# Graph attention with a residual LayerNorm: row statistics on VectorE, and the last three groups finished one by one

## What was changed

For groups 0 to 12 GpSimd stops after the residual and signals VectorE; VectorE takes mean and variance of the four blocks with bn_stats and bn_aggr, in its loop body three units after the row's flush, and GpSimd then subtracts, scales and stores. The last three groups are finished on VectorE by a function that is called once for each: group 13 behind the last unit's masks, group 14 behind its row flush, group 15 behind the last column flush. GpSimd scales and stores group 13, and raises the variances of groups 14 and 15 to the power; VectorE scales these two and SyncE stores each by itself.

```diff
+    STATS_LAG = 3
 # SyncE
-            sp.wait_ge(last_step, LAST_STEPS)
-            sp.dma_start(out_rows[:, ON_POOL * GB:NB, :], res[:, ON_POOL * GB:NB, :]).then_inc(stored_last, 16)
-            sp.wait_ge(stored_last, 16)
+            for i in range(ON_POOL + 1, NG):
+                sp.wait_ge(last_step, LAST_READY * (NG - ON_POOL) + GB * (i - ON_POOL))
+                sp.dma_start(out_rows[:, i * GB:(i + 1) * GB, :], res[:, i * GB:(i + 1) * GB, :]).then_inc(stored_last, 16)
 # GpSimd, groups 0 to 12
-                n = row_sums(rows, cent, n + 6)
-                ts(mean[:, :], cent[:, :, 0], 1.0 / D, None, ALU.mult).then_inc(epi_step, 1)
-                tt(cent[:, :, :], rows, bc(mean[:, :], D), ALU.subtract).then_inc(epi_step, 1)
-                tt(sq[:, :, :], cent[:, :, :], cent[:, :, :], ALU.mult).then_inc(epi_step, 1)
-                n = row_sums(sq, sq, n + 3)
-                ts(var[:, :], sq[:, :, 0], 1.0 / D, LN_EPS, ALU.mult, ALU.add).then_inc(epi_step, 1)
-                tt(var[:, :], var[:, :], half[:, 0:GB], ALU.pow).then_inc(epi_step, 1)
-                tt(rows, cent[:, :, :], bc(var[:, :], D), ALU.mult).then_inc(epi_step, 1)
+                tt(lower, lower, att[:, :, :], ALU.add).then_inc(rows_made, 1)
+                pool.wait_ge(row_stats, STATS * (i + 1))
+                n = scale_rows(i, row_mv[:, i % 2, :, :], n + 5)   # power, subtract, multiply
                 pool.dma_start(out_rows[:, i * GB:(i + 1) * GB, :], rows).then_inc(stored, 16)
 # GpSimd, last groups
-            pool.wait_ge(last_step, LAST_STEPS - NLB)
-            tt(var_l[:, :], var_l[:, :], half[:, :], ALU.pow).then_inc(last_rstd, 1)
+            pool.wait_ge(last_step, LAST_READY)
+            n = scale_rows(ON_POOL, mv_last(ON_POOL), n)
+            pool.dma_start(...)                                    # group 13
+            for i in range(ON_POOL + 1, NG):
+                pool.wait_ge(last_step, LAST_READY * (i - ON_POOL + 1))
+                tt(rstd, rstd, half[:, 0:GB], ALU.pow).then_inc(last_rstd, 1)
 # VectorE
+            def row_statistics(i):
+                dve.wait_ge(rows_made, i + 1)
+                mv_i = row_mv[:, i % 2, :, :]
+                for b in range(GB):
+                    nc.vector.bn_stats(mv_i[:, b, 0:6], res[:, i * GB + b, :]).then_inc(row_stats, 1)
+                dve.wait_ge(row_stats, STATS * i + GB)
+                for b in range(GB):
+                    nc.vector.bn_aggr(mv_i[:, b, 6:8], mv_i[:, b, 0:6]).then_inc(row_stats, 1)
+                dve.wait_ge(row_stats, STATS * i + 2 * GB)
+                nc.vector.tensor_scalar(mv_i[:, :, 7:8], mv_i[:, :, 7:8], LN_EPS, None, ALU.add).then_inc(row_stats, 1)
+            def finish(i):
+                # waits for the group's flushes, then on this group's four blocks: reciprocal, add the two
+                # partial sums, multiply, leaky ReLU, residual, 4 bn_stats, 4 bn_aggr, add LN_EPS
+                ...
                 if k - 1 in ROW_END:
                     flush_row(ROW_END[k - 1], k - 1)
+                if k == U:
+                    finish(NG - 2)
                 if k < U:
                     mask_i(k)
                 if is_off(k):
                     mask_j(k)
+                if k == U - 1:
+                    finish(NG - 3)
+                if k - STATS_LAG - 1 in ROW_END and ROW_END[k - STATS_LAG - 1] < ON_POOL:
+                    row_statistics(ROW_END[k - STATS_LAG - 1])
                 if k - 1 in COL_END:
                     flush_column(COL_END[k - 1], k - 1)
-            # the same steps as in finish(), on the twelve blocks of groups 13 to 15 together,
-            # then 12 tensor_scalar (subtract, multiply) behind GpSimd's one power
+            finish(NG - 1)
+            for i in range(ON_POOL + 1, NG):
+                dve.wait_ge(last_rstd, i - ON_POOL)
+                for b in range(GB):
+                    then(nc.vector.tensor_scalar(row, row, mv_b[:, 6:7], mv_b[:, 7:8], ALU.subtract, ALU.mult))
```

More of the change, by code:

```diff
@@ L52, in gnn_kernel @@
     EARLY = {6: 0, 9: 1, 12: 2}
+    STATS_LAG = 3
     ON_POOL = 13
-    NLB = (NG - ON_POOL) * GB
     BIG = 64.0 * HS * HS
@@ L117, in gnn_kernel @@
         gam, bet, btc, bts, bn_a, bn_b, exp_bias = (cols[:, i:i + 1] for i in range(7))
-        half = sb("half", [P, NLB], F32)
+        half = sb("half", [P, GB], F32)
+        row_mv = sb("row_mv", [P, 2, GB, 8], F32)
         minus_one = sb("minus_one", [P, GB], F32)
@@ L127, in gnn_kernel @@
         leak = cent[:, :, :].rearrange("p (s c) n -> p s (c n)", s=2).rearrange("p s (b n) -> p s b n", b=GB)
-        sq = sb("sq", [P, GB, D], F32)
-        mean = sb("mean", [P, GB], F32)
         var = sb("var", [P, GB], F32)
@@ L158, in gnn_kernel @@
         flushed = sem("flushed")
-        epi_step, stored = sem("epi_step"), sem("stored")
+        epi_step, rows_made, row_stats, stored = sem("epi_step"), sem("rows_made"), sem("row_stats"), sem("stored")
         last_step, last_rstd, stored_last = sem("last_step"), sem("last_rstd"), sem("stored_last")
@@ L163, in gnn_kernel, with att_last, mv_last, rden_last @@
         NPAR = 6 + 2
[L166 to L171, removed]
+        def att_last(i):
+            return f_b[:, i - ON_POOL, 0:GB * DH].rearrange("p (b n) -> p b n", b=GB)
+        def mv_last(i):
+            return f_b[:, i - ON_POOL, GB * DH:GB * (DH + 8)].rearrange("p (b n) -> p b n", b=GB)
+        def rden_last(i):
+            return f_b[:, i - ON_POOL, GB * (DH + 8):GB * (DH + 9)].rearrange("p (b o) -> p b o", o=1)
+        STATS = 2 * GB + 1
+        LAST_READY = 6 + 2 * GB
         def group_sums(i):
@@ L215, in _ @@
                              ).then_inc(adj_loaded[s][1], 16)
-            sp.wait_ge(last_step, LAST_STEPS)
-            sp.dma_start(out_rows[:, ON_POOL * GB:NB, :], res[:, ON_POOL * GB:NB, :]).then_inc(stored_last, 16)
-            sp.wait_ge(stored_last, 16)
+            for i in range(ON_POOL + 1, NG):
+                sp.wait_ge(last_step, LAST_READY * (NG - ON_POOL) + GB * (i - ON_POOL))
+                sp.dma_start(out_rows[:, i * GB:(i + 1) * GB, :], res[:, i * GB:(i + 1) * GB, :]).then_inc(stored_last, 16)
+            sp.wait_ge(stored_last, 16 * (NG - ON_POOL - 1))
         @block.gpsimd
@@ L271, in bc, with scale_rows @@
                 return v.rearrange("p (b o) -> p b o", o=1).to_broadcast([P, GB, w])
[L273 to L280, removed]
+            def scale_rows(i, mv_i, n):
+                rows = res[:, i * GB:(i + 1) * GB, :]
+                tt(var[:, :], mv_i[:, :, 7], half[:, 0:GB], ALU.pow).then_inc(epi_step, 1)
+                tt(cent[:, :, :], rows, mv_i[:, :, 6:7].to_broadcast([P, GB, D]), ALU.subtract).then_inc(epi_step, 1)
+                pool.wait_ge(epi_step, n + 2)
+                tt(rows, cent[:, :, :], bc(var[:, :], D), ALU.mult).then_inc(epi_step, 1)
+                pool.wait_ge(epi_step, n + 3)
+                return n + 3
             n = 0
@@ L298, in _ @@
                 pool.wait_ge(epi_step, n + 5)
-                tt(lower, lower, att[:, :, :], ALU.add).then_inc(epi_step, 1)
-                pool.wait_ge(epi_step, n + 6)
-                n = row_sums(rows, cent, n + 6)
-                ts(mean[:, :], cent[:, :, 0], 1.0 / D, None, ALU.mult).then_inc(epi_step, 1)
-                pool.wait_ge(epi_step, n + 1)
-                tt(cent[:, :, :], rows, bc(mean[:, :], D), ALU.subtract).then_inc(epi_step, 1)
-                pool.wait_ge(epi_step, n + 2)
-                tt(sq[:, :, :], cent[:, :, :], cent[:, :, :], ALU.mult).then_inc(epi_step, 1)
-                pool.wait_ge(epi_step, n + 3)
-                n = row_sums(sq, sq, n + 3)
-                ts(var[:, :], sq[:, :, 0], 1.0 / D, LN_EPS, ALU.mult, ALU.add).then_inc(epi_step, 1)
-                pool.wait_ge(epi_step, n + 1)
-                tt(var[:, :], var[:, :], half[:, 0:GB], ALU.pow).then_inc(epi_step, 1)
-                pool.wait_ge(epi_step, n + 2)
-                tt(rows, cent[:, :, :], bc(var[:, :], D), ALU.mult).then_inc(epi_step, 1)
-                n += 3
-                pool.wait_ge(epi_step, n)
-                pool.dma_start(out_rows[:, i * GB:(i + 1) * GB, :], rows).then_inc(stored, 16)
-            pool.wait_ge(last_step, LAST_STEPS - NLB)
-            tt(var_l[:, :], var_l[:, :], half[:, :], ALU.pow).then_inc(last_rstd, 1)
-            pool.wait_ge(stored, 16 * ON_POOL)
+                tt(lower, lower, att[:, :, :], ALU.add).then_inc(rows_made, 1)
+                pool.wait_ge(row_stats, STATS * (i + 1))
+                n = scale_rows(i, row_mv[:, i % 2, :, :], n + 5)
+                pool.dma_start(out_rows[:, i * GB:(i + 1) * GB, :], rows).then_inc(stored, 16)
+            pool.wait_ge(last_step, LAST_READY)
+            n = scale_rows(ON_POOL, mv_last(ON_POOL), n)
+            pool.dma_start(out_rows[:, ON_POOL * GB:(ON_POOL + 1) * GB, :], res[:, ON_POOL * GB:(ON_POOL + 1) * GB, :]
+                           ).then_inc(stored, 16)
```

(43 more changed lines are left out.)

## The computation

```python
Hn  = (x - mean(x, 0)) * rsqrt(var(x, 0) + 1e-5) * gamma + beta      # over the nodes
Hx  = Hn @ Wt + bt
e   = sigmoid(Hx @ Hx.T)                                             # 8192 x 8192, symmetric
Am  = where(adj > 0, e, -9e15);  Am[i, i] = 1.0
Aw  = softmax(Am, axis=1)
out = concat([leaky(Hn @ W1 + b1), leaky(Aw @ (Hn @ W2 + b2))], -1)  # 64 + 64 columns
y   = x + out
x   = (y - mean(y, -1)) / sqrt(var(y, -1) + 1e-5)                    # LayerNorm of each row
```

## Baseline

| | |
|---|---|
| time, median of 3 runs | 1151.32 us (1149.25 to 1151.93) |
| profiled execution: its own time / span in the trace | 1152.48 us / 1150.6 us |
| busy: TensorE matmul, VectorE, ScalarE, GpSimd | 1107.6, 1087.3, 919.5, 498.7 us |
| chain of work that ended last | PE 93%, DVE 3%, issue 2%, ACT 1% |
| granted TensorE clock, mean | 0.988 |
| median from issue to landing, 256 KB store (GpSimd queue) / 768 KB store (SyncE queue) | 3.6 us / 4.1 us |

### Its profile

One profiled execution on the slowest core, in us unless ns is written; L12 is line 12 of the kernel. 1 busy time (PEld: TensorE's weight loads), 2 busy tenths in 40 slices (PEclk: granted clock), 3 DMA queues, 4 the chain that ended last, 5 costly groups with the idle time before them and its releaser, 6 DMA issues.

```text
span 1150.6 us, 35887 instructions
## 1 busy us (share of the span) xinstructions
PE 1107.6 (96%) x15236; PEld 898.2 (78%) x15236; DVE 1087.3 (94%) x1058; ACT 919.5 (80%) x1345; POOL 498.7 (43%) x508
## 2 busy tenths in 40 slices
PE   5989999999999999999999999999999999999992
PEld 4667777778888888888888888888888888888872
DVE  4789999999999999999999999999999999999996
ACT  3668888888888888888888888888888888888870
POOL 1314444446400550081046037055091636397996
PEclk9999999999999999999999999999999999999997
DMA  9037777679888888888888888888888888888851
GB/s 297 2 115 247 249 249 242 223 226 321 271 260 258 257 268 262 257 255 269 262 258 269 262 263 262 270 257 265 259 257 270 257 267 257 266 257 267 268 153 37
DMA packets 147392, 279.34 MB, mean 243 GB/s; under 512 B 5472, under 2 KB 15328, under 8 KB 147232
## 3 DMA queue, kind: packets, MB, share of 16 engines
q1 hardware_dynamic: 145040, 273.43, 77.6%
q0 software_dynamic: 1040, 3.41, 0.9%
q10 hardware_dynamic: 1152, 0.20, 0.1%
HBM read 272.83 MB, written 4.19 MB: 241 GB/s over the span
## 4 chain that ended last, share of the span: by engine, by line
PE 93%; DVE 3%; issue 2%; ACT 1%; POOL 0%; ACTq 0%; DVEq 0%; POOLq 0%
PE pt_ps L652 19%; PE adj_t L614 10%; PE sc L593 10%; PE sc L594 10%; PE sc L597 10%; PE acc_j L623 8%; PE acc_i L623 7%; PE acc_j L627 6%; PE acc_i L627 5%; PE acc_j L626 1%; PE acc_j L625 1%; PE acc_i L626 1%; PE pt_ps L569 1%; PE acc_i L625 1%; DVE p_j L459 1%
## 5 line engine op out<-in xcount | busy, mean ns | idle before, releaser
L441 DVE TENSOR_TENSOR f_b<-f_b 128x1024 f16<-128x1024 f32 x272 | 389.8, 1434 | 0.0
L368 ACT COPY p_t<-pt_ps 128x512 f32<-128x512 f32 x480 | 257.3, 588 | 132.9 <-PE pt_ps L652 132.9
L354 ACT ACTIVATE f_b<-sc 128x512 f32<-128x512 f32 x544 | 324.7, 598 | 36.1 <-PE sc L597 17.4
L448 DVE SCALAR_TENSOR_TENSOR p_i<-adj_t,f_b 128x1024 f32<-128x1024 bf16 x272 | 330.5, 1215 | 8.1 <-DVE f_b L441 5.0
L359 ACT ACTIVATE f_b<-f_b,cols 128x1024 f32<-128x1024 f32 x272 | 313.5, 1152 | 8.9
L459 DVE SCALAR_TENSOR_TENSOR p_j<-ring,f_b 128x1024 f32<-128x1024 f32 x240 | 305.8, 1274 | 0.0
L652 PE MATMUL pt_ps<-ident_f,p_j 128*128 128x128 f32 x1920 | 257.0, 277 | 1.4 <-DVE p_j L459 1.4
L288 POOL TENSOR_TENSOR rden<-acc_s,minus_one 128x4 f32<-128x4 f32 x13 | 14.1, 1082 | 455.2 <-DVE acc_s L472 444.6
L593 PE MATMUL sc<-xt 128*128 128x512 f16 x544 | 206.7, 380 | 1.2 <-DVE xt L414 1.2
L652 PEld LDWEIGHTS pt_ps<-ident_f,p_j 128*128 128x128 f32 x1920 | 205.9, 141 | 1.9 <-DVE p_j L459 1.8
L594 PE MATMUL sc<-xt 128*128 128x512 f16 x544 | 206.6, 380 | 0.0
(11 more groups left out here) (108 smaller groups left out, 1532.1 us busy)
## 6 DMA issues: line engine op xcount, KB each, us to landing
ring<-in_adj_dram SPq DMA_DIRECT2D x256, 1024.0 KB, 5.5
res<-in_x_dram SPq DMA_DIRECT2D x8, 512.0 KB, 7.4
out_dram<-res POOLq DMA_DIRECT2D x13, 256.0 KB, 3.6
out_dram<-res SPq DMA_DIRECT2D x1, 768.0 KB, 4.1
wt<-in_L_gnn_Wt_dram ACTq DMA_DIRECT2D x1, 64.0 KB, 5.7
w<-in_L_gnn_W_dram ACTq DMA_DIRECT2D x2, 32.0 KB, 5.9
b<-in_L_gnn_b_dram ACTq DMA_DIRECT2D x2, 32.0 KB, 6.1
cols<-in_L_gnn_gamma_dram ACTq DMA_DIRECT2D x1, 0.5 KB, 2.9
```

Of the source, the lines that this page charges most:

```text
L354: nc.scalar.activation(f_b[:, u % NF, h * GW:(h + 1) * GW], sc[(2 * u + h) % NSC][:, :], ACT.Tanh, scale=0.5 / (HS * HS)).then_inc(tanh_do ...
L441: tt(f.bitcast(F16)[:, 0::2], f, f.bitcast(BF16)[:, 1::2], ALU.subtract).then_inc(split_done, 1)
L448: stt(out=p_i[:, u % 2, :], in0=adj_t[:, :], scalar=0.0, in1=f_b[:, u % NF, :], op0=ALU.is_gt, op1=ALU.mult).then_inc(masked_i, 1)
```

## Timing with the edit

Run time went up by 0.77%.

The changed kernel takes 1159.47 us in the median (1158.57 to 1159.66, six runs) against 1151.05 us before (1149.25 to 1151.93). The ratio is 1.0077 with a 95% interval of 1.0065 to 1.0088: it is slower by 8.4 us, where 1148.5 us with a range of 1144 to 1155 had been forecast. The profiled execution took 1159.59 us, with a span of 1157.8 us.

What follows compares the result with a forecast made beforehand. The prediction took TensorE to bound the loop, with VectorE running only a short lead ahead. Loop stall less relief added 3.3 us and the end saved 6: 1151.3 + 3.3 - 6 = 1148.5 us, range 1144 to 1155.

Steps and rivals of the forecast that it cites:

- TensorE sets the pace of the loop: In the loop, TensorE is the limit: busy 200 of 200 us, and 199.33 where GpSimd works hardest.
- The relief on dropping GpSimd's row sums: In the loop, GpSimd's row sums cost almost nothing today, so dropping them returns perhaps 1 to 3 us.
- The stall: In the loop, VectorE's lead absorbs part of about 1.4 us of statistics; 0.4 to 0.7 us lost per group, 5 to 9 us.
- GpSimd's work costs the loop almost nothing: In the loop, TensorE completes 2840 matmuls where GpSimd works hardest, against 2848, so the row sums cost almost nothing.
- The sum: Whole kernel: loop stall less relief about +3 to +4 us, end 6 us shorter: 1151.3 + 3.3 - 6 = 1148.5 us.
- The rival named in the prediction: In the loop, VectorE's lead absorbs nothing; all 13 x 1.4 = 18 us land on TensorE, 1163 us; no separate chance given.
- The end: After the last flush, group 13 finishes during TensorE's last unit, then about 3.3 us a group: 6 us earlier, range 4 to 8.

## Afterwards

### Why the prediction was wrong

**The main cause, shown.** The changed kernel is slower because GpSimd starts its subtraction and multiplication right behind VectorE's statistics, in the one unit in which VectorE has no lead over TensorE. The lead is the time from the end of a mask on VectorE to the start of what uses it on TensorE. The statistics hold VectorE for 1.41 us and leave 0.05 to 0.10 us of it; the scaling then stretches the next column mask from 1.22 to 1.96 us and the next split from 1.39 to 1.67 us, and TensorE waits. With the statistics and without the scaling in the loop the kernel took 1146.06 us, with the scaling (by constants) and without the statistics 1143.39 us, with both 1159.47 us. With both, but GpSimd's scaling held back by one to three units, it took 1148.96 us: 10.5 us less for the same work.

**TensorE sets the pace of the loop: right.** From 900 to 1100 us, where rows end most often, it was busy 200.0 of 200 us with the statistics alone and with the scaling alone, and 196.9 us in the changed kernel.

**The relief on dropping GpSimd's row sums, forecast as 1 to 3 us: right.** With neither row sums nor statistics the last mask ended 3.75 us earlier than before (1123.18 against 1126.93 us). The two traces already differed by 1.3 us before the first row had ended, where no row sum had run; that leaves about 2.4 us.

**The stall, forecast as 0.4 to 0.7 us for each of 13 groups, 5 to 9 us: the step that failed.** It was about 1.2 us a group: ten units behind a row's end take 41.9 us in the changed kernel, against 40.7 us with the scaling alone. Statistics of 1.4 us were sized correctly (measured 1.41), and in 11 of the 13 places the lead did absorb them nearly whole. In the first, TensorE waited 0.4 us for them, and in the last, 1.5 us. Alone they left the last mask 3.2 us later than the scaling alone did, 0.25 us a group and less than forecast. What was left out is GpSimd's answer to VectorE's signal. The forecast treated the cost of GpSimd's work and the cost of the statistics as terms of a sum. They are not: together they cost 13.4 us more than the statistics without the scaling. An estimate from the traces: 12 places at 1.1 us and the last at 1.5 us make 14.7 us; less 2.4 us of relief that is 12.3 of the 13.2 us by which the loop grew.

That GpSimd's work costs the loop almost nothing was read from 200 us of the trace before, in which TensorE was busy 199.33 us. The missing 0.67 us are two waits of the same kind. One of them, on GpSimd, VectorE and TensorE of the kernel before:

```profile
930.01 1.04 POOL L313 TENSOR_TENSOR res<-cent,var 128x512 f32<-128x512 f32 x1
930.11 2.03 DVE L459 SCALAR_TENSOR_TENSOR p_j<-ring,f_b 128x1024 f32<-128x1024 f32 x1
932.19 1.09 PE L652 MATMUL pt_ps<-ident_f,p_j 128*128 128x128 f32 x8 [0.32 <-DVE p_j L459]
```

Four column masks of that trace are stretched to 2.03 to 2.05 us, each by a multiplication on GpSimd that started 0.07 to 0.10 us ahead, and TensorE waits for a mask four times there, 1.4 us in all. So a stretched mask could cost time even without statistics in front of it; the handover from VectorE brought it about in 12 groups of 13, with the lead used up each time.

**The sum: wrong by itself too.** A stall of 5 to 9 us less a relief of 1 to 3 us is +2 to +8 us, in the middle +5, and not the +3 to +4 us that were entered for the loop. With +5 the forecast would have been about 1150 us, still far from 1159.47; the traces show +13.2.

**The rival named in the prediction, that the lead absorbs nothing and 18 us land on TensorE (1163 us): right in its direction, wrong in its mechanism.** Against the scaling alone the last mask did come 17.0 us later (1140.13 against 1123.18), but that this is near 18 is chance. The lead absorbed the statistics, but for the last group's, and was missing for what came next.

**The end, forecast as 6 us shorter: right in size.** From the last mask to the end of the span it went from 23.7 to 17.7 us. The reason given was incomplete. With the new end but GpSimd's row sums kept, the end took 21.8 us and the kernel 1150.06 us, no different from before within the interval: GpSimd was busy with group 12 until 1137.37 us, and the last powers waited for it. So about 4 of the 6 us come from freeing GpSimd, which the forecast had booked as relief in the loop only.

Why a GpSimd operation stretches a VectorE one can be read from which ones it stretches. The column mask and the split, with both inputs in SBUF, became longer; the row mask, which reads one input from PSUM, stayed at 1.20 to 1.28 us. At one such place the subtraction ran from 1033.56 to 1034.61 us, and the column mask that had been issued at 1033.73 us ended 1.08 us after that, about as long as it takes by itself.

The Trainium skill, "SBUF — State Buffer", section "Who interferes with whom", says that a VectorE instruction with two SBUF inputs contends with a GpSimd instruction that reads SBUF, and that the one that issues first keeps the shared ports for its whole length. By that rule the masks should be stretched when the subtraction starts first, and GpSimd's operation when VectorE's does. This case's traces agree with both: the column mask took 1.96 us behind a subtraction that started 0.17 us earlier, and with the scaling held back, a subtraction that started 0.73 us behind a split took 1.54 us, where it takes 1.04 to 1.05 us undisturbed, and the split its usual 1.40 us. The recorded starts do not always tell who was first: a multiplication recorded 0.02 us ahead of a mask took 3.45 us and the mask its usual 1.25 us. Nor was the whole recorded length always held: a split that started 0.29 us behind GpSimd's power of 128 x 4 still took 1.40 us.

What was not tried: statistics split over several units, which might keep some lead for the scaling. Why the statistics alone cost 1.5 us at the last of the 13 places stays open.

### What to carry to other kernels

An engine that runs just ahead of the bottleneck has a lead, and two disturbances that each fit into it can together exceed it every time if one triggers the other: when work is handed over by a semaphore, the answer of the other engine comes in the same unit, each time. Read the lead at the place of the change (the end of an operation against the start of what uses it), not from busy shares over a long stretch, and subtract everything from it that the handover starts. If it does not suffice, hold the answer back a few units: here that was worth 10.5 us with no work removed. And look at the few places where the stretch already costs something before the change: four waits in the trace before were the warning here.

### What the runs showed of the hardware

Either of the two engines can be the one that is slowed. GpSimd's multiplication of 128 x 512 took 1.04 us at the quiet end, 1.90 us behind a stretched mask and 3.45 us beside a mask and a split of the usual length, of which the mask started 0.02 us after it by the record; even its power of 128 x 4 took 2.06 us instead of 1.04 where a split had started 0.17 us earlier. So the delay did not only move the collision: in 11 of 13 groups it turned it round, and the engine with time to spare paid for it.

Statistics of four blocks of 128 x 128 are cheap on VectorE: 0.88 us for four bn_stats, 0.38 us for four bn_aggr and 0.17 us for the addition, 1.41 us with the waits between them. With GpSimd's halving additions in their place, and the last three groups finished one by one, GpSimd was still on group 12 until 11.3 us after the last mask.
